# A graph network on one core: GpSimd's drains taken out, the waits kept

## The diff under test

Three `pool.drain()` are taken out: ahead of the second stage's gathers, ahead of the third stage's, and ahead of the last chunk's scatters. The block is opened with `no_gpsimd_drain=True`. All waits on semaphores stay, that for all scatters too.

```diff
--- before.py
+++ after.py
@@ -353,7 +353,8 @@
         def lines_there(k):
             return line_in[k % 3], through(k, 3, (16, 32, 32))
 
-        block = ctx.enter_context(nc.Block())
+
+        block = ctx.enter_context(nc.Block(no_gpsimd_drain=True))
 
         @block.sync
         def _(sp):
@@ -688,8 +689,6 @@
                     wait(pool, m_T_ps, count(t // TC - RING))
                 x_rows(t, er_in[t // TC % RING])
 
-
-            pool.drain()
             pool.wait_ge(rows_found, 1)
             landed(x1_stored, 32, 2)
             for c in range(NCH):
@@ -716,11 +714,9 @@
 
             pool.wait_ge(stored_by_ready, 1)
             for c in range(NCH):
-                if c == NCH - 1:
-                    pool.drain()
-                elif c >= FINE:
+                if FINE <= c < NCH - 1:
                     dense_landed(c)
-                elif c % 4 == 0:
+                elif c < FINE and c % 4 == 0:
                     dense_landed(c + 3)
                 pool.wait_ge(t_out_sb, count(c))
                 for t in range(c * TC, (c + 1) * TC):
```

## What the kernel has to compute

```python
h_dst, h_src = x[dst], x[src]
messages = relu(concat([h_dst, h_src, edge_features]) @ W_m1 + b_m1) @ W_m2 + b_m2
aggregated = segment_sum(messages, dst, N)
x1 = layernorm(x + layer_norm(x + relu(concat([x, aggregated]) @ W_u1 + b_u1) @ W_u2 + b_u2, gamma, beta))
# inv_deg: 1 / number of edges that end in a node
h = relu(x1 @ W_self1 + (segment_sum(x1[src], dst, N) * inv_deg) @ W_neigh1 + b1)
y = h @ W_self2 + (segment_sum(h[src], dst, N) * inv_deg) @ W_neigh2 + b2
out = layernorm(x1 + y)
```

## Where the time went without the edit

| | us |
|---|---|
| time, median of 3 runs (range) | 1346.84 (1345.39 to 1348.05) |
| the profiled execution's own time | 1347.01 |
| its span | 1345.3 |
| PE busy | 1297.1 (96%) |
| VectorE (DVE) busy | 1077.1 (80%) |
| GpSimd (POOL) busy | 950.9 (71%) |
| ScalarE (ACT) busy | 892.7 (66%) |
| the 196 scatters, busy (mean of one) | 193.3 (986 ns) |

### One profiled run, no edit

The page is one execution under the profiler, slowest core; times in us unless marked ns, Lnnn a source line. Parts: engine busy times, 40 slices in busy tenths (PEclk is TensorE's granted clock), DMA queues, the critical chain, the costliest instruction groups (busy, mean ns, idle before and its releaser), DMA issues.

```text
span 1345.3 us, 27468 instructions
## 1 busy us (share of the span) xinstructions
PE 1297.1 (96%) x9282; PEld 1085.1 (81%) x9282; DVE 1077.1 (80%) x2108; ACT 892.7 (66%) x1815; POOL 950.9 (71%) x992
## 2 busy tenths in 40 slices
PE   6899999999999999899999999999999999999994
PEld 5677777877787787699988998888888888888883
DVE  5777777777777777677787776999999998888884
ACT  3466666666666665566656666777777777777773
POOL 6777777777777770776677661777777777777774
PEclk9899999999999999899999999999999999999997
DMA  5344544444554542577777775767766632333331
GB/s 156 74 112 112 114 111 104 112 112 106 107 123 96 115 109 64 142 191 188 181 189 196 187 187 136 187 182 177 181 178 168 180 110 83 99 102 103 102 95 56
DMA packets 298677, 179.18 MB, mean 133 GB/s; under 512 B 233393, under 2 KB 237819, under 8 KB 298517
## 3 DMA queue, kind: packets, MB, share of 16 engines
q1 hardware_dynamic: 265717, 144.78, 41.0%
q0 software_dynamic: 31424, 30.95, 11.2%
q10 hardware_dynamic: 1396, 1.68, 0.4%
HBM read 120.32 MB, written 60.01 MB: 134 GB/s over the span
## 4 chain that ended last, share of the span: by engine, by line
PE 55%; POOL 28%; issue 10%; DVE 2%; DMA 2%; POOLq 1%; SPq 1%; ACT 1%; ACTq 0%; DVEq 0%
POOL er L642 15%; POOL out_rows L731 13%; PE psF L784 9%; PE psE L784 8%; PE psM L777 4%; PE psM L784 4%; PE psG L784 4%; PE psG L835 4%; PE psF L801 3%; PE psF L777 3%; PE psG L777 2%; PE psE L935 1%; PE psM L871 1%; PE psM L860 1%; PE psM L935 1%
## 5 line engine op out<-in xcount | busy, mean ns | idle before, releaser
L642 POOL DMA_INDIRECT er<-in_x,edges x376 | 362.6, 964 | 114.6 <-issue 114.3
L642 POOL DMA_INDIRECT er<-x_rows,rows x196 | 188.8, 963 | 110.8 <-issue 54.8
L642 POOL DMA_INDIRECT er<-h_rows,rows x196 | 188.3, 960 | 87.9 <-issue 58.8
L731 POOL DMA_INDIRECT out_rows<-held,edges x196 | 193.3, 986 | 69.5 <-issue 69.2
L1488 DVE TENSOR_TENSOR_SCAN psM<-same,psM 64x512 f32<-64x512 f32 x98 | 125.1, 1276 | 10.1 <-DMA inv<-inv_line 4.8
L784 PE MATMUL psM<-bd_c,held 128*128 128x128 f32 x784 | 125.0, 275 | 0.1
L784 PE MATMUL psF<-bd_u,f_U 128*128 128x128 f32 x632 | 122.4, 275 | 0.6 <-ACT f_U L1067 0.6
L784 PE MATMUL psF<-bd_c,f_xT 128*128 128x128 f32 x632 | 122.2, 275 | 0.0
L784 PEld LDWEIGHTS psM<-bd_c,held 128*128 128x128 f32 x784 | 107.1, 192 | 8.1 <-issue 4.1
L1427 DVE TENSOR_REDUCE n_var<-held 128x8 f32<-128x512 f32 x98 | 66.8, 682 | 54.4 <-ACT held L1071 54.0
L1075 ACT ACTIVATE f_std<-f_var,eps_c 128x8 f32<-128x8 f32 x196 | 58.1, 296 | 68.9 <-DVE f_var L1427 68.3
(11 more groups left out here) (241 smaller groups left out, 3626.0 us busy)
## 6 DMA issues: line engine op xcount, KB each, us to landing
xd<-in_x SPq DMA_DIRECT2D x98, 256.0 KB
out_rows<-g_out SPq DMA_DIRECT2D x98, 256.0 KB, 2.5
held<-src_line SPq DMA_DIRECT2D x49, 256.0 KB, 3.4
x_rows<-held SPq DMA_DIRECT2D x98, 128.0 KB
same<-same_line SPq DMA_DIRECT2D x98, 128.0 KB
inv<-inv_line SPq DMA_DIRECT2D x98, 128.0 KB
h_rows<-late SPq DMA_DIRECT2D x98, 128.0 KB, 2.6
same<-same_line SPq DMA_DIRECT2D x49, 130.0 KB
```

The lines of the kernel that those rows point to most:

```text
L642: pool.indirect_dma_start(into, None, table, bass.IndirectOffsetOnAxis(index, 0)).then_inc(s, 16)
L731: pool.indirect_dma_start(out, bass.IndirectOffsetOnAxis(edges[:, SIDX, t:t + 1], 0), held[:, t * H:(t + 1) * H], None, bounds_check=bound ...
```

## A guess before measuring

The end was taken as set by GpSimd's last four scatters and the last dense store, for which the very last scatter waits. 1346.84 less 5.7 for the third drain, none for the others, gave 1341.1 us, range 1338.5 to 1344.0.

## On the chip

Change in run time: -0.37%.

The changed kernel took 1341.73 us (median of 20 runs, 1339.72 to 1348.18); the kernel before, timed beside it, 1347.16 us. The medians lie 5.4 us apart; the ratio is 0.9963 with a 95% interval of 0.9954 to 0.9971, so 0.37% less by the ratio, which is some 5.0 us with a range of 3.9 to 6.2. The profiled execution took 1340.96 us with a span of 1339.3 us, against 1347.01 and 1345.3.

The account below looks back on a forecast made before the run.

Parts of the forecast that it names:

- closing drain: At the block's end, after the last scatter: taking it out was given 0 to 1.5 us and counted as none.
- The first two drains: Ahead of the waits for a stage's stores, where GpSimd sat 33.2 and 28.4 us: both worth zero.
- The third drain's 7.30 us: Idle GpSimd ahead of the last chunk's scatters: removal brings 5.7 us, 1.6 us go to the last dense store.
- The bound: At the last wait: reached near 1334.2 without the drain, ended by the last dense store near 1335.8, not 1341.57.
- the 2.3 us taken: Landing of the last dense store, issued at 1333.5: median 2.3 us, so landed near 1335.8.
- The way to the other side: Last scatter queues behind 7.3 us of earlier scatters' descriptor work after the store's landing: 1349 us; chance of slower 0.03.

## Looking back

### Why the prediction was right, and where it was not

The main cause of the measured 5.4 us: no drain of GpSimd is left that has to be paid on the path. A drain after many indirect DMAs holds GpSimd for some 7.3 us, and whichever drain comes next collects it. Before, that was the one ahead of the last chunk of scatters. With that one put back alone the kernel took 1345.3 us, the time of the kernel before beside it (1345.8). With that one alone taken out and the block's closing drain left, it took 1348.5 us, because the closing drain then cost 7.6 us instead of 0.4 us. Only with both out did it fall, to 1341.7 us against 1347.2 us. In the traces the piece from the last scatter's end to the end of the span says the same: 1.9 us with both drains, 1.5 with only the one ahead of the last chunk, 9.1 with only the closing one, 1.5 with neither.

Point by point:

- The first two drains are worth nothing, as forecast. They ended 25 and 21 us before the waits for the stores behind them did, and those waits are as long without them (32.7 and 28.4 us, before 33.2 and 28.4).
- The third drain's 7.30 us lie on the path and the last dense store takes part of them back: as forecast. The bound was sized a little too kindly. The prediction let GpSimd begin the last chunk's bound loads and waits when the engine came free, and reach the last wait 5.7 us later; without the drain the sequencer did the first of them ahead, while the engine worked, and GpSimd waited for dense stores twice. This did not change the time, since the last store was the limit either way. The prediction also let the last scatter alone wait for that store, and begin some 0.85 us behind its landing; in fact the third of the last four waits for it as well, and the last begins 2.08 us behind it, 1.2 us later than was taken. The landing itself took 1.99 us and not the 2.3 us taken. At equal progress of the dense rows the drain gave 4.9 us, not 5.7.
- The closing drain was counted as nothing and given 0 to 1.5 us. In the two traces it is 0.4 us, so the number was near. The step behind it was wrong: its worth was taken from the kernel before alone, as if each drain had a cost of its own. The closing drain was cheap only because another stood four scatters ahead of it. That the forecast held in spite of this step is luck: the change took the closing drain out as well. Had it been kept, the same 5.7 us would have been forecast and the sign would have been wrong, 1348.5 us instead of 1341.1.
- 4.9 and 0.4 make 5.3 us, against 5.4 us between the medians (3.9 to 6.2 by the ratio's interval) and 5.7 forecast.
- The way to the other side had been that the 7.3 us are work of earlier scatters which the last scatter would queue behind, with 1349 us as the time (by its own terms, a start at 1344 and the 4.4 us from there to the time before, it is 1348.4). Half of it holds: the cost does come from earlier DMAs, since a second drain right behind the first took 47 ns. But only a drain collects it. Without one the last scatter began 2.08 us behind the store's landing, the spacing that the third scatter and the waits between them make, and its rows took the same 1.5 us to the end of the span as in the runs that had a drain ahead of it.

What takes the place of the drain as an order is the wait on each DMA's semaphore. The Trainium skill, page "DMA: Bandwidth & Descriptors", section "Two DMAs through the same engine are not ordered", says that the completion semaphore is the ordering a kernel author has: with its full increment the data has landed. The trace agrees as far as times can: a wait for the semaphores of all 192 earlier scatters was through about 1.6 us behind the last one, where the drain took 7.3 us, and cost the kernel nothing (1340.4 us).

The Trainium skill, page "VectorE: DVE Perf Modes", section "The DRAIN you can't avoid", gives about 12 ns for the drains of the runtime's preamble and postamble, on all five engines. The drains measured here are others, the kernel's own and its block's on GpSimd, and that figure is not theirs: 47 ns with nothing to collect, 7 to 8.6 us behind 100 and more indirect DMAs.

What the drain works off is open. It is not the landing of the rows: that was over after some 1.6 us, and the closing drain, behind the waits for all landings, still took 7.6 us. Idle time of GpSimd does not work it off either: with the last chunk's drain out and the closing one left, the engine stood idle for 2.08 and 3.42 us in the last chunk, and the closing drain cost its 7.6 us. Whether it goes by the number of DMAs since the last drain or by the time since then is open too. That it is bookkeeping of the descriptors that GpSimd wrote is a guess; no run here shows it.

### What to carry to other kernels

Count a GpSimd drain behind many indirect DMAs as a debt that the next drain collects and not as the price of that instruction: taking out one of several moves it to the next, and the one at the block's close sits where nothing covers it. Take out all that lie on the path, and let semaphore waits on the DMAs do the ordering. A drain in a place where GpSimd waits anyway costs nothing, but it saves something only when few DMAs follow: here one stood in such a wait 388 DMAs ahead of the last chunk, and the next still cost 7.3 us. And when a wait is taken away, look how many of the following instructions hang on the next limit: here two scatters and not one hung on the last store, which took 1.2 us of the gain.

### What the runs showed of the hardware

- A GpSimd drain held the engine 1.3 us after 4 indirect DMAs, 3.0 after 12, 3.3 after 24, 4.0 after 48, and 7.0 to 8.6 us after 100 to 976; a drain right behind another took 47 ns.
- The closing drain, behind waits for the landing of all scatters, cost 0.4 us with another drain four scatters ahead and 7.6 us without it.
- Taking out one drain made the kernel slower, 1348.5 against 1345.8 us, though the last scatter began 6.1 us earlier in its trace (1336.31 against 1342.42): the piece behind it grew from 1.9 to 9.1 us.
- The row of a drain is longer than what it costs: 12.26 us in the trace, of which 5.0 us ran while the engine still worked on the scatters queued ahead.
